# Fronts, routing, logarithm and combinations laid over the scan steps in smaller pieces, with tiles loaded early

### What is the reference?

```python
xn = layernorm(x)
# layer 0, mixer: a selective scan (256 channels, 16 states)
xs, z = split(xn @ W_in);  xc = silu(causal_conv4(xs) + conv_b)
dbl = xc @ W_x                       # 64 columns for dt, 16 for B, 16 for C
dt = softplus(dbl[:, :64] @ W_dt + b_dt)
h = exp(dt * A) * h + (dt * xc) * B  # over 1024 tokens, for each channel and state
y = (sum over states of h * C + xc * D) * silu(z)
s = y @ W_out
# layer 0, experts: 8 experts of 352, top 2 by softmax, one shared expert of 192
f = sum over top 2 of w_e * expert_e(xn) + shared(xn)
x = x + s * silu(f)
# layer 1: linear attention (no softmax) as mixer; 8 experts of 176, top 2 with
# weights normed to sum 1, and a shared expert scaled by a sigmoid gate
```

### Which lines change?

Each stage is split and its pieces get step numbers of their own. `first` takes the first half of `bn_stats` from `norm`; `route` keeps softmax and top 2, and `pick` gets what follows (one-hots, running counts, weights). `slots` ends with the slots, and the table of each tile's expert becomes `experts`, with a semaphore of its own, so that scatters wait for the slots alone. `ln_first` is the first of three operations of the logarithm's argument. A combination has seven or eight pieces instead of six, one or more steps apart. Stages `z`, `zsilu`, `gram`, `pm`, `wm` and `attn` also get other steps. At the end of each step the plan loads tiles whose rows are ready by the next step, up to four ahead; before, tiles were loaded where a lane started a job. Routed rows become available to the lanes at step 27 instead of 25 (layer 0, batch 1), 50 instead of 48, 82 instead of 80 (batches 2, 3); in layer 1 at 66 instead of 67, 98 instead of 97, 115 instead of 114, 128 instead of 127. The number and size of arithmetic operations stay as they were.

```diff
+    FRONT = dict(first=1, norm=2, xn=3, xT=4, logits=6, top=7, route=8, pick=9, rank=10, slots=11, experts=14, scatter=12)
+
+    def front(l, b, s, per_step=3, **moved):
+
+        o = {kind: s + place for kind, place in {**FRONT, **moved}.items()}
+        whole = cols(l, b) == (0, CT)
+        for kind in ("first", "norm", "xn", "logits", "top", "route"):
+            at(o[kind], kind, l, b)
+        at(o["xT"], "xT", l, b, 0)
+        if whole:
+            at(o["xT"] + 1, "xT", l, b, 1)
         if dense(l, b):
-            at(s + 6, "comb", l, b)
-            avail[l, b, "dense"] = s + 5
+            at(o["pick"], "comb", l, b)
+            avail[l, b, "dense"] = o["pick"]
             return
-        at(s + 6, "route", l, b)
-        at(s + 7, "rank", l, b)
-        at(s + 8, "slots", l, b)
+        for kind in ("pick", "rank", "slots", "experts"):
+            at(o[kind], kind, l, b)
         count = TOPK * cols(l, b)[1]
         for i in range(count):
-            at(s + 9 + i // per_step, "scatter", l, b, i)
-        if l == 1 and b < LAST:
-            at(s + 2, "gram", b)
-            at(s + 3, "pm", b)
-            at(s + 4, "wm", b)
-            at(s + 11, "attn", b, 0)
-            at(s + 12, "attn", b, 1)
-        avail[l, b, "shared"] = s + 4
-        avail[l, b, "routed"] = s + 10 + count // per_step + (2 if (l, b) == (1, 0) else 0)
+            at(o["scatter"] + i // per_step, "scatter", l, b, i)
+        avail[l, b, "shared"] = o["xT"] + (2 if whole else 1)
+        avail[l, b, "routed"] = max(o["scatter"] + 1 + count // per_step, o["experts"] + 1)
 
...
-        at(s + (9 if q > 1 else 8), "ln", q)
-        at(s + (10 if q > 1 else 9), "dt", q)
+        late = 0 if q in (1, CH - 1) else 2
+        at(s + 8 + late - (late > 0), "ln_first", q)
+        at(s + 8 + late, "ln", q)
+        at(s + 9 + late, "dt", q)
 
     for q in range(1, CH):
         mixer_front(q, 16 * (q - 1) + XS_AT)
     for q in range(CH):
-        at(16 * q + Z_AT, "z", q, 0)
-        at(16 * q + Z_AT + 2, "z", q, 1)
-        at(16 * q + Z_AT + 3, "zsilu", q)
+        for k in range(DK):
+            at(16 * q + (10 + k if q == 0 else 1 + 3 * k if q == CH - 2 else 1 + 8 * k if q == CH - 1 else Z_AT[k]), "z", q, k)
+        at(16 * q + {0: 12, CH - 2: 7}.get(q, 14), "zsilu", q)
     for b in range(1, NB):
         at(max(0, 32 * (b - 1) - 6), "xload", b)
-        front(0, b, 32 * (b - 1) + (10 if b == 1 else FRONT0_AT), 3)
-
-    for s, kind in enumerate(("logits", "top", "route", "rank", "slots")):
+        if b == 1:
+            front(0, b, 0, first=8, norm=9, xn=11, xT=12, logits=14, top=15, route=17, pick=18, rank=19, slots=20, experts=22, scatter=21)
+        else:
+            front(0, b, 32 * (b - 1))
+
+    for s, kind in ((0, "logits"), (1, "top"), (2, "route"), (2, "pick"), (3, "rank"), (4, "slots"), (6, "experts")):
         at(s, kind, 0, 0)
     for i in range(TOPK * CT):
         at(5 + i // 3, "scatter", 0, 0, i)
     avail[0, 0, "shared"], avail[0, 0, "routed"] = 1, 11
     for b in range(LAST):
         s = 32 * (b + 1)
-        at(s - 1, "fetch", 0, b)
+        at(s - (8 if b == 2 else 1), "fetch", 0, b)
         at(s, "fetch_mixed", 0, b)
-        for part in range(6):
-            at(s + (4 if b == 0 else 0) + (-1, 0, 1, 2, 3, 3)[part], "combine", 0, b, part)
-        front(1, b, s + (FRONT1_AT if b < NB - 2 else 3), 3)
+        for part, step in enumerate(((3, 4, 5, 7, 10, 10, 15), (0, 2, 4, 7, 10, 10, 15), (-7, -6, -5, -1, 1, 2, 2))[b]):
+            at(s + step, "combine", 0, b, part)
+        if b < NB - 2:
+            front(1, b, s + 16)
+        else:
+            front(1, b, s, 4, first=3, norm=3, xn=4, xT=6, logits=9, top=9, route=10, pick=11, rank=12, slots=13, experts=14, scatter=14)
+        for kind, place in zip(("gram", "pm", "wm"), (28, 29, 30) if b < NB - 2 else (8, 11, 13)):
+            at(s + place, kind, b)
+        for part in range(2):
+            at(s + (31, 33)[part] if b < NB - 2 else s + (14, 15)[part], "attn", b, part)
...
-    front(1, LAST, 7 * NS + 2, 2)
-    front(1, LAST + 1, 8 * NS + 1, 0)
+    front(1, LAST, 7 * NS, 2, first=2, norm=2, xn=3, xT=5, logits=6, top=6, route=7, pick=8, rank=9, slots=10, experts=12, scatter=11)
+    front(1, LAST + 1, 8 * NS, first=1, norm=1, xn=2, xT=3, logits=4, top=4, route=5, pick=6)
...
-        for part in range(6):
-            at(s1 + (6 if b else 7) + part if b < LAST - 1 else STEPS + (4, 4, 4, 6, 7, 8)[part], "combine", 1, b, part)
+        for part, step in zip(range(-1, 7), ((104, 106, 107, 108, 111, 113, 115, 116), (121, 124, 125, 126, 127, 129, 131, 132),
+                                             tuple(STEPS + k for k in (4, 4, 4, 4, 6, 7, 8, 8)))[b]):
+            at(step, "combine", 1, b, part)
...
         plan += extras.get(step, [])
+        for lane in (0, 1):
+            while fetched[lane] < min(tiled[lane] + 4, len(lanes[lane])) and avail[lanes[lane][fetched[lane]][:3]] <= step + 1:
+                plan.append(("tile", lane, fetched[lane]))
+                fetched[lane] += 1
...
-                        pe.wait_ge(slots_ready, rank_no[l, b])
+                        pe.wait_ge(experts_ready, rank_no[l, b])
...
-            def moments(src, c0, c1):
-
-                for c in range(c0, c1):
+            def moments(src, c0, c1, done=0):
+
+                for c in range(c0 + done, c1):
...
-                        moments(src, *cols(l, b))
+                        c0, c1 = cols(l, b)
+                        moments(src, c0, c1, (c1 - c0) // 2)
+                elif kind == "first":
+                    l, b = a
+                    src = x if l == 0 or b >= LAST else xr
+                    if l == 0:
+                        dve.wait_ge(x_in, 16 * (b + 1))
+                    c0, c1 = cols(l, b)
+                    for c in range(c0, c0 + (c1 - c0) // 2):
+                        dve.bn_stats(stats[:, c, :], src[:, c, :])
...
+                elif kind in ("pick", "comb"):
+                    l, b = a
+                    c0, c1 = cols(l, b)
+                    cs, bb = slice(c0, c1), min(b, LAST)
                     link(dve.tensor_copy(idf[:, cs], idx[:, cs, 0:TOPK]))
                     io = iota8.rearrange("p (o e) -> p o e", o=1).broadcast_to([P, c1 - c0, NE])
                     for k in range(TOPK):
                         last = dve.tensor_tensor(oh[:, k, cs], io, idf[:, cs, k:k + 1].broadcast_to([P, c1 - c0, NE]), ALU.is_equal)
                     link(last)
-                    if kind == "route":
+                    if kind == "pick":
...
-                    link(dve.tensor_copy(slots[l][b][:], slotf[:]))
-
+                    dve.tensor_copy(slots[l][b][:], slotf[:]).then_inc(slots_ready, 1)
+                elif kind == "experts":
+                    l, b = a
                     link(dve.tensor_tensor(cmp[:], tile_no.rearrange("p (j o) -> p j o", o=1).broadcast_to([P, TILES, NE]),
                                            incl[:].rearrange("p (o e) -> p o e", o=1).broadcast_to([P, TILES, NE]), ALU.is_ge))
                     link(dve.tensor_reduce(tef[:], cmp[:], op=ALU.add, axis=AX))
-                    dve.tensor_scalar(expert[l][b][:], tef[:], float(NE - 1), None, ALU.min).then_inc(slots_ready, 1)
+                    dve.tensor_scalar(expert[l][b][:], tef[:], float(NE - 1), None, ALU.min).then_inc(experts_ready, 1)
...
-                elif kind == "ln":
+                elif kind == "ln_first":
 
                     q, = a
                     if q == 0:
...
                     g = xs[:, :, 0:HALF]
                     dve.wait_ge(act_chain, 2 * q + 2)
                     link(dve.tensor_scalar(g, ca[:], 1.0, None, ALU.add))
+                elif kind == "ln":
+                    q, = a
+                    g = xs[:, :, 0:HALF]
...
-                    if l == 1 and part == 0:
+                    if part == -1:
                         dve.wait_ge(fetched, 32 * (n + 1))
                         link(dve.tensor_tensor(so[:], so[:], per_token(sg[:, b, :], P), ALU.mult))
+                        continue
                     if on_pool(l, b) and part < TOPK:
                         continue
                     if part == 0:
...
                         dve.tensor_tensor(gy[:, 0], gy[:, 0], so[:], ALU.add).then_inc(sum_ready, 1)
                     elif part == 4:
                         dve.wait_ge(tg_ready, n + 1)
+                        link(dve.scalar_tensor_tensor(out=gy[:, 0], in0=gy[:, 1], scalar=1.0, in1=gy[:, 0], op0=ALU.add, op1=ALU.mult))
+                    elif part == 5:
                         dve.wait_ge(mixed_fetched, 16 * (n + 1))
-                        link(dve.scalar_tensor_tensor(out=gy[:, 0], in0=gy[:, 1], scalar=1.0, in1=gy[:, 0], op0=ALU.add, op1=ALU.mult))
+                        link(dve.tensor_tensor(gy[:, 0], gy[:, 0], sr[:], ALU.mult))
                     else:
-                        link(dve.tensor_tensor(gy[:, 0], gy[:, 0], sr[:], ALU.mult))
```

(26 more changed lines are left out.)

### Where does the old version spend its time?

The page is one execution under the profiler, slowest core; times in us unless marked ns, Lnnn a source line. Parts: engine busy times, 40 slices in busy tenths (PEclk is TensorE's granted clock), DMA queues, the critical chain, the costliest instruction groups (busy, mean ns, idle before and its releaser), DMA issues.

```text
span 1163.3 us, 16984 instructions
## 1 busy us (share of the span) xinstructions
PE 909.8 (78%) x4556; PEld 640.5 (55%) x4556; DVE 960.7 (83%) x1804; ACT 610.5 (52%) x1593; POOL 609.4 (52%) x422
## 2 busy tenths in 40 slices
PE   3476677867767778886888878798886888889878
PEld 1353465645545655564655656575554556556556
DVE  3787889899889898889789998999789887977455
ACT  2444546564447544654556555665555465555233
POOL 1348326658526535685237762584867547325630
PEclk9576889997789988899899999999987898989998
DMA  9944345456334434564235544466644366344201
GB/s 278 305 116 126 81 94 123 120 126 193 85 93 115 121 85 109 135 175 142 77 95 127 162 102 102 108 186 149 174 113 115 104 143 154 98 110 124 72 7 32
DMA packets 168650, 144.71 MB, mean 124 GB/s; under 512 B 15680, under 2 KB 135536, under 8 KB 168560
## 3 DMA queue, kind: packets, MB, share of 16 engines
q10 hardware_dynamic: 39776, 67.47, 24.7%
q1 hardware_dynamic: 121104, 60.43, 18.3%
q0 software_dynamic: 7680, 15.74, 4.4%
HBM read 106.88 MB, written 36.70 MB: 123 GB/s over the span
## 4 chain that ended last, share of the span: by engine, by line
PE 35%; DVE 33%; issue 13%; POOL 8%; ACT 7%; DMA 2%; ACTq 1%; another core or an unknown queue 0%; DVEq 0%; SPq 0%; POOLq 0%
DVE pA L1399 11%; PE pM L981 6%; PE pH L887 4%; POOL dBx L790 4%; DVE hj L1435 4%; PE pM L971 4%; PE p L946 3%; PE pG L943 3%; PE pU L944 3%; POOL rows_in L732 2%; DVE hj L1447 2%; PE pH L959 2%; PE pG L946 2%; DVE xn L1228 1%; DVE hc L1407 1%
## 5 line engine op out<-in xcount | busy, mean ns | idle before, releaser
L790 POOL TENSOR_TENSOR dBx<-dtx,bcb 128x1024 f32<-128x1024 f32 (+1 forms) x144 | 304.9, 2118 | 397.3 <-DVE pA L1399 374.6
L887 PE MATMUL pH<-const,hc 128*128 128x128 f32 x1024 | 160.9, 304 | 41.0 <-DVE hc L1407 38.1
L1399 DVE TENSOR_TENSOR_SCAN pA<-pA,carry,dBx 128x512 f32<-128x512 f32 (+1 forms) x160 | 162.9, 1064 | 33.0 <-ACT pA L1001 21.7
L1001 ACT ACTIVATE pA<-dt,am 128x512 f32<-128x512 f32 (+1 forms) x288 | 173.8, 638 | 19.4 <-DVE hc L1407 11.3
L1399 DVE TENSOR_TENSOR_SCAN pA<-pA,dBx 128x512 f32<-128x512 f32 x128 | 149.8, 1216 | 25.4 <-POOL dBx L790 12.9
L1407 DVE TENSOR_TENSOR hc<-pA,bcb 128x1024 f32<-128x1024 f32 (+1 forms) x144 | 159.3, 1106 | 5.0
L887 PEld LDWEIGHTS pH<-const,hc 128*128 128x128 f32 x1024 | 128.1, 156 | 62.3 <-DVE hc L1407 45.9
L971 PE MATMUL pM<-const,hj 128*128 128x128 f32 (+3 forms) x636 | 130.0, 302 | 35.6 <-DVE hj L1447 10.4
L732 POOL DMA_INDIRECT rows_in<-xn,slots x120 | 129.8, 1082 | 30.0 <-issue 28.2
L1181 ACT ACTIVATE yj<-pM 128x128 f32<-128x128 f32 x236 | 65.5, 278 | 139.5 <-PE pM L981 131.0
L971 PEld LDWEIGHTS pM<-const,hj 128*128 128x128 f32 (+3 forms) x636 | 73.1, 140 | 110.2 <-issue 83.8
(11 more groups left out here) (206 smaller groups left out, 1535.2 us busy)
## 6 DMA issues: line engine op xcount, KB each, us to landing
bcb<-bc_rows ACTq DMA_DIRECT2D x112, 512.0 KB
rows_out<-yj SPq DMA_DIRECT2D x236, 64.0 KB
xg<-rows_in SPq DMA_DIRECT2D x176, 64.0 KB
bcb<-bc_rows ACTq DMA_DIRECT2D x32, 256.0 KB
rows_in<-gy SPq DMA_DIRECT2D x8, 512.0 KB, 8.5
mixed<-s_st SPq DMA_DIRECT2D x12, 256.0 KB
so<-rows_out SPq DMA_DIRECT2D x6, 512.0 KB
sr<-mixed SPq DMA_DIRECT2D x6, 512.0 KB
```

The lines of the kernel that those rows point to most:

```text
L790: pool.tensor_tensor(dBx[:, N % 2, :, 0:t1 - t0], dtx[q % 2][:, :, t0:t1], row, ALU.mult).then_inc(dBx_ready, 1)
L887: last = mm(pH[:, half, c * DI + k * P:c * DI + (k + 1) * P], hc[:, N % 2, k, t * P:(t + 1) * P], ident, is_transpose=True, start=(n == 0 ...
L1001: A(pA[:, k, 0:t1 - t0], dt[q % 2][:, k, t0:t1], ACT.Exp, scale=am[:, k, n:n + 1]).then_inc(decay_ready, 1)
L1399: dve.tensor_tensor_scan(pA[:, k, 0:w], pA[:, k, 0:w], dBx[:, N % 2, k, 0:w], carry[:, k, N % NS:N % NS + 1] if N in carry_after else 0.0, ...
```

### What were the times without the change?

| | before |
|---|---|
| time, median of 3 runs | 1166.15 us |
| the profiled execution: time, span | 1165.11 us, 1163.3 us |
| VectorE (DVE) busy | 960.7 us, 83% |
| TensorE (PE) busy | 909.8 us, 78% |
| ScalarE (ACT) busy | 610.5 us, 52% |
| GpSimd (POOL) busy | 609.4 us, 52% |
| chain that ended last | PE 35%, DVE 33%, issue 13%, POOL 8%, ACT 7%, DMA 2% |
| mean granted TensorE clock | 0.892 |

### What did the forecast say?

VectorE was taken to bound the scan steps, its 903 us of work a floor. Gains of 15 us (waits inside stages) and 9 us (bursts), less 2 us, made 22 us: 1144 us, range 1115 to 1172 us.

### Faster or slower?

Run time went down by 2.6%.

| | before | after |
|---|---|---|
| time, median of 4 runs | 1166.41 us (1158.54 to 1166.69) | 1133.51 us (1126.85 to 1136.79) |
| the profiled execution: time, span | 1165.11 us, 1163.3 us | 1126.85 us, 1123.9 us |
| VectorE busy in the span | 960.7 us | 960.6 us |
| TensorE busy in the span | 909.8 us | 895.5 us |
| VectorE idle in the scan steps (stretch minus busy) | 138.0 us | 97.8 us |

The change makes the kernel faster: ratio 0.974, 95% interval 0.9704 to 0.9776. The profiled run of after is its fastest, so the two traces differ by 39.4 us of span where the medians differ by 32.9 us.

The account below looks back on a forecast made before the run.

Parts of the forecast that it names:

- VectorE sets the pace: In the scan steps VectorE is busy 903.0 of 1041 us, a floor; only its 138 us of idleness can be won.
- The sum, 22 us, to 1144 us: Whole kernel: 15 + 9 - 2 = 22 us gained, giving 1144 us, range 1115 to 1172 us.
- The 2 us set against the gain: Split stages bring a few more waits and routed rows become ready about a step later: 2 us lost.
- Moving the stages apart hides 15 of 20.9 us of waits: Inside fronts and logarithm, VectorE's waits of 8.3, 6.2 and 6.4 us: stages a step apart win 15 us.
- Bursts make TensorE late: During whole combinations or routings TensorE falls late; smaller pieces and earlier tiles win 9 of VectorE's 27.1 us tanh wait.
- TensorE's wait of up to 13.2 us for `hc`: At TensorE's weight loads: hc comes late during VectorE's bursts, waits up to 13.2 us, 45.9 us in all.
- The rival: Last 79 us: later routed rows add two steps of 7.2 us, about 1180 us; chance of over 1% slower 0.12.

### Why was the prediction right in its direction, and where it was wrong?

The main cause: VectorE's work in single steps became shorter, so that the other engines run dry less often. Undoing the splits, with nearly every stage at its new place or a step from it and the tiles loaded early, took the kernel from a ratio of 0.9744 (0.9696 to 0.9792) to 0.9911 (0.9881 to 0.9942), some two thirds of the gain. VectorE's waits for the tanh of the expert jobs, which comes to it through TensorE and ScalarE, then rose in the scan steps from 12.8 to 25.3 us, its waits for the logits from 16.8 to 24.7, those for `dBx` from 3.7 to 9.0. Early tile loads are the second part: without them the ratio was 0.9838 (0.9796 to 0.9879). The parts overlap, so such losses are not to be summed.

- **VectorE sets the pace, its work is a floor, and only idle time can be won.** Right as to the floor: it was busy 903.0 us in the scan steps before and 903.2 us after, and its idle time there fell from 138.0 to 97.8 us. It did not set the pace alone: the chain that ended last ran 35% over TensorE and 33% over VectorE before, 32 and 37% after.
- **The sum, 22 us, to 1144 us.** 32.9 us were measured, to 1133.51 us: the right way and inside the range, but made of other terms than were named. That it came out inside is partly luck, as a term that went the wrong way was made up for by waits that the sum left out. The 2 us set against the gain for new waits and later rows of the routed jobs were not measured apart by any run.
- **Moving the stages apart hides 15 of 20.9 us of waits inside the fronts and the logarithm.** This step failed. The three waits it rested on (ranks, logits, logarithm) became 31.7 us instead of shrinking: ranks 8.3 to 1.7, logits 6.2 to 20.8, logarithm 6.4 to 9.2. The change puts `logits` and `top` of the late fronts into one step, and VectorE waited up to 8.7 us there; with the fronts back at their old steps, where `top` stands a step behind `logits`, the logits cost 2.5 us in the scan steps and the ranks 7.6. Besides, 6.4 us of the sum lay ahead of the scan steps and 3.8 us behind them, which a list by windows would have told; in the steps the three went from 10.8 to 19.9 us.
- **Bursts make TensorE late and VectorE then waits for the tanh; a third of 27.1 us, 9 us, comes back.** The mechanism was right, the row only in part. That wait fell to 16.3 us, by 10.8, but 16.1 of the 27.1 us lay behind the scan steps; in the steps it fell from 11.0 to 2.7. The burst is paid in more waits than the one that was counted: in the scan steps the tanh of the 352-wide jobs fell from 21.3 to 9.2 us and the scan's wait for `dBx` from 18.3 to 4.5, and both wait for longer again with the splits undone. The scan's wait for the decay fell as well, from 32.8 to 23.2, but it was 28.1 us in a second trace of the changed kernel and did not rise with the splits undone. Together these four waits fell by 43.8 us in the steps, while the three inside the fronts and the logarithm rose by 9.1.
- **TensorE's wait of up to 13.2 us for `hc`, 45.9 us in all, was read as the mark of the bursts.** Wrong wait. The longest of its waits ends with the first scan product, at 44 us, before any stage that the change moves can crowd a step; the total was 47.1 us after, with a longest of 15.0. The mark was TensorE's wait for the gates (`pG` for `hj`), 50.3 us with a longest of 6.0, which became 40.0 and 3.3.
- **Missing from the sum: the clock behind a burst.** TensorE was idle for 5.99 us while VectorE worked through a step with a routing and the end of a combination, and its granted clock then fell from 1.00 to 0.50; two pairs of matmuls took 2.92 us instead of the 1.60 us that the same work took 11 us later.
- **The rival, two steps' jobs pushed into the tail.** It did not come about: the stretch behind the scan steps went from 79.0 to 76.9 us.

Pieces count for more than places in the fronts: with their stages run whole at the new places the ratio was 0.9855 (0.9795 to 0.9914), with them run whole at the old places 0.9879 (0.9837 to 0.9922), which is not clear of the first. Size and place are not wholly apart, however: joining moves pieces too, most by a step and two operations of two combinations by five, and no run held every step number while it changed the size alone. That the lower clock behind a burst costs time of its own is read from the trace and was not separated from the idleness that brings it.

### What carries over to other kernels?

When engines walk one common list in order and the busiest is near full, count its work by step and not by stage: here one step with a burst of 4.8 us left TensorE idle for 4.87 us, and the time came back as waits of stages that nobody touched. Split the long stages ahead of moving them, load what a lane starts on ahead of its start, and list waits by window before adding them up. The Trainium skill, page "Perfetto Trace Analysis", section "Optimization Strategy", advises interleaving regimes where the most-contended engine changes over time; here the regimes are a few microseconds long, VectorE at 3.93 of 4 us and then TensorE at 4.00 of 4 us. The runs agree: with the work of one regime laid into the other in smaller pieces the time fell from 1166.41 to 1133.51 us.

### What did the runs show of the hardware that was not expected?

The granted clock of TensorE fell and rose again around a single long step: 1.00, 0.72, 0.50 and 0.93 in four successive windows of 4 us, in the first of which it had been busy 0.39 us. Its mean over a run does not tell the kernels apart, however: over 13 runs of the kernel before on one chip it went from 0.883 to 0.913, while the time stayed between 1159.4 and 1166.7 us, and the profiled runs of the changed kernel had 0.916 at a span of 1123.9 us and 0.898 at 1128.2 us.
